# Transposing DMAs in place of TensorE transposes for the experts' input rows, in a fused attention and mixture-of-experts kernel

**Trace summary.** The page is one execution under the profiler, slowest core; times in us unless marked ns, Lnnn a source line. Parts: engine busy times, 40 slices in busy tenths (PEclk is TensorE's granted clock), DMA queues, the critical chain, the costliest instruction groups (busy, mean ns, idle before and its releaser), DMA issues.

```text
span 1950.4 us, 31199 instructions; the slowest of 8 cores (1940.5 to 1950.6 us)
## 1 busy us (share of the span) xinstructions
PE 1847.7 (95%) x10105; PEld 894.7 (46%) x10304; DVE 1276.7 (65%) x2229; ACT 813.6 (42%) x2233; POOL 220.7 (11%) x213
## 2 busy tenths in 40 slices
PE   4998569999999999999999999999999999999999
PEld 2443334544445544454444544454444544445444
DVE  2758658863678646886468746786467864587644
ACT  3446455521355343553435434444335534263200
POOL 4631211200002000120001100020000200011000
PEclk9999868999999999999999999999999999999999
DMA  8996974766363565436544384544745364633443
GB/s 277 342 334 132 131 136 120 189 168 237 130 186 118 155 233 166 137 131 193 196 151 152 109 259 151 158 146 123 246 166 151 117 191 158 170 109 130 143 153 136
DMA packets 98250, 332.97 MB, mean 171 GB/s; under 512 B 56480, under 2 KB 56480, under 8 KB 65056
## 3 DMA queue, kind: packets, MB, share of 16 engines
q1 hardware_dynamic: 92864, 284.04, 45.0%
q0 software_dynamic: 5232, 46.94, 10.7%
HBM read 303.97 MB, written 48.23 MB: 181 GB/s over the span
## 4 chain that ended last, share of the span: by engine, by line
PE 86%; DVE 4%; issue 4%; ACT 2%; DMA 2%; SPq 1%; DVEq 1%; POOL 1%; ACTq 0%; POOLq 0%
PE bank L395 42%; PE bank L454 15%; PE bank L436 5%; PE bank L540 5%; PE bank L638 5%; PE bank L486 5%; PE bank L619 2%; PE bank L576 2%; PE bank L606 1%; SPq L269 1%; PE bank L561 1%; PE bank L603 1%; DVE F L983 1%; PE bank L653 1%; DMA xs<-wall 1%
## 5 line engine op out<-in xcount | busy, mean ns | idle before, releaser
L395 PE MATMUL bank<-we,h2T 128*128 128x512 bf16 x3974 | 922.8, 379 | 9.6 <-DVE gat L1177 1.7
L950 DVE SCALAR_TENSOR_TENSOR xs<-bank,gat,xs 128x512 f32<-128x512 f32 x512 | 384.0, 750 | 351.6 <-PE bank L395 350.8
L395 PEld LDWEIGHTS bank<-we,h2T 128*128 128x128 bf16 x4096 | 387.0, 98 | 427.2 <-issue 11.1
L323 POOL TENSOR_TENSOR F<-F,sml 128x512 bf16<-128x512 bf16 x128 | 132.9, 1039 | 1415.4 <-DVE sml L1072 1415.4
L454 PE MATMUL bank<-F,wm 128*128 128x512 bf16 x1253 | 277.7, 380 | 4.2 <-ACT R L753 2.7
L835 ACT ACTIVATE F<-bank,sml 128x128 bf16<-128x128 f32 x512 | 181.2, 367 | 99.2 <-DVE sml L1064 98.2
L454 PEld LDWEIGHTS bank<-F,wm 128*128 128x128 bf16 x1280 | 125.4, 98 | 154.9 <-issue 5.3
L753 ACT ACTIVATE R<-bank,cpfs 128x512 f32<-128x512 f32 x64 | 43.9, 686 | 156.2 <-DVE F L983 122.5
L826 ACT ACTIVATE F<-bank 64x128 bf16<-64x128 f32 x224 | 61.2, 273 | 111.7 <-PE bank L619 109.5
L991 DVE SCALAR_TENSOR_TENSOR R<-R 128x512 f32<-128x512 f32 x64 | 48.0, 749 | 89.9 <-ACT R L759 89.9
L1045 DVE TENSOR_SCALAR kt<-bank,cphs 64x512 bf16<-64x512 f32 x128 | 89.6, 738 | 25.5 <-PE bank L561 23.1
(11 more groups left out here) (131 smaller groups left out, 1878.4 us busy)
## 6 DMA issues: line engine op xcount, KB each, us to landing
we<-wscr SPq DMA_DIRECT2D x128, 1024.0 KB, 5.8
wm<-wscr SPq DMA_DIRECT2D x84, 1024.0 KB, 5.4
wscr<-wall POOLq DMA_DIRECT2D x16, 1024.0 KB, 13.6
out<-xs SPq DMA_DIRECT2D x32, 512.0 KB, 7.8
xs<-wall POOLq DMA_DIRECT2D x14, 1024.0 KB, 9.8
xs<-x SPq DMA_DIRECT2D x7, 2048.0 KB, 8.7
we<-wall POOLq DMA_DIRECT2D x14, 1024.0 KB, 10.3
wscr<-wm SPq DMA_DIRECT2D x6, 1024.0 KB, 19.3
```

The source lines that it names most:

```text
L323: gp.tensor_tensor(pb[j % 3][:, :].rearrange("p (g n) -> p g n", n=128), pb[j % 3][:, :].rearrange("p (g n) -> p g n", n=128), sml[:, RS + ...
L395: mm = pe.matmul(b[:, :], hT[:, kc * 512 + tb * 128:kc * 512 + (tb + 1) * 128], we[ui % NE][:, kc * 512:(kc + 1) * 512], start=(kc == 0), ...
L950: v.scalar_tensor_tensor(dst, bk[6 + k % 2][:, :], gat[(t - 1) % 2][:, tb * 8 + e:tb * 8 + e + 1], dst, OP.mult, OP.add).then_inc(v_ec, 1)
```

**Starting point.**

| | before |
|---|---|
| time, median of 3 runs | 1953.08 us (1952.2 to 1954.05) |
| span of the profiled execution | 1950.4 us (cores 1940.5 to 1950.6 us) |
| TensorE busy, matmuls | 1847.7 us, 95% of the span |
| VectorE busy | 1276.7 us, 65% |
| ScalarE busy | 813.6 us, 42% |
| chain that ended last | PE 86%, DVE 4%, issue 4%, ACT 2%, DMA 2% |
| transposing DMAs | 48 issues, median 5.1 us to landing |

**Reference program.**

```python
def _rmsnorm(x, gamma):
    return gamma * x * jax.lax.rsqrt(jnp.mean(x * x, axis=-1, keepdims=True) + EPS)
...
h = _rmsnorm(x, gamma1)
q = (h @ Wq + bq).reshape(b, t, H, HD)
kv = ((h @ Wdown + bdown) @ Wup + bup).reshape(b, t, H, 2 * HD)
k, v = jnp.split(kv, 2, axis=-1)
att = jnp.einsum('bthd,btgd->bthg', q, k) / np.sqrt(HD).astype(np.float32)
att = jax.nn.softmax(att, axis=-1)
out = jnp.einsum('bthg,btgd->bthd', att, v).reshape(b, t, D)
x = x + (out @ Wo + bo)
h2 = _rmsnorm(x, gamma2)
gate = jax.nn.softmax(h2 @ Wg + bg, axis=-1)
combined = jnp.einsum('btd,edf,bte->btf', h2, We, gate)
return x + combined
...
x = x + _L0_attn_ref(_layernorm(x, axis=-1), ...)
x = x + _L0_ffn_ref(_layernorm(x, axis=-1), ...)
```

**Modification.** In the second tile and all later ones (t from 1) TensorE's 32 transposes (`t3`) are gone. SyncE issues four transposing DMAs, one for each 128 rows, from `tm` to `h2T`, placed in its program behind the next tile's `s_t1` transposes and five expert pieces after `wo`. VectorE waits for all four and multiplies the eight chunks of `h2T` by gamma2 in place (`g2mul`), one piece ahead of the gate. The gate comes nine pieces after `wo` without a break, where it was seven, the transposes, and two. The number of pieces behind the gate is the same. The first tile keeps its transposes.

```diff
--- before.py
+++ after.py
@@ -25,10 +25,11 @@
 NE = 3
 NEC = 64
 
-A_WIN, A_ABV, A_WOUT, A_T2, A_S0, A_WO, A_T3, A_GATE = 2, 4, 8, 1, 3, 2, 7, 2
+A_WIN, A_ABV, A_WOUT, A_T2, A_S0, A_WO, A_GATE = 2, 4, 8, 1, 3, 2, 9
+A_H2 = 5
 A_ATT = 34
-A_END = NEC - (A_WIN + A_ABV + A_WOUT + A_T2 + A_S0 + A_ATT + A_WO + A_T3 + A_GATE)
-A_END1 = NEC - (A_S0 + A_ATT + A_WO + A_T3 + A_GATE)
+A_END = NEC - (A_WIN + A_ABV + A_WOUT + A_T2 + A_S0 + A_ATT + A_WO + A_GATE)
+A_END1 = NEC - (A_S0 + A_ATT + A_WO + A_GATE)
 
 
 def _act_set_id(nc, funcs):
@@ -148,7 +149,8 @@
     v_nb3, v_t3, v_gm, v_gt = sem("v_nb3"), sem("v_t3"), sem("v_gm"), sem("v_gt")
     v_st1, v_nm1, v_ec, v_xu = sem("v_st1"), sem("v_nm1"), sem("v_ec"), sem("v_xu")
     g_set, g_pn = sem("g_set"), sem("g_pn")
-    s_t1, s_t2, s_wd, g_wd = sem("s_t1"), sem("s_t2"), sem("s_wd"), sem("g_wd")
+    s_t1, s_t2, s_t3 = sem("s_t1"), sem("s_t2"), sem("s_t3")
+    s_wd, g_wd = sem("s_wd"), sem("g_wd")
 
 
     def opair(j, hl, r):
@@ -283,7 +285,14 @@
                     sync.wait_ge(a_l1a, (t + 1) * 4 + b + 1)
                     sync.dma_start(out=F1[:, :].rearrange("p (k n) -> p k n", n=TT)[:, :, b * 128:(b + 1) * 128],
                                    in_=tm1[:, b * D:(b + 1) * D], transpose=True).then_inc(s_t1, 16)
-            ec(t, A_T3 + A_GATE + (A_END1 if t == 1 else A_END))
+            ec(t, A_H2)
+            if t == 1:
+                sync.wait_ge(s_cv[10], 16)
+            for b in range(NB):
+                sync.wait_ge(a_h2, t * 4 + b + 1)
+                sync.dma_start(out=h2T[t % 2][:, :].rearrange("p (k n) -> p k n", n=TT)[:, :, b * 128:(b + 1) * 128],
+                               in_=tm[:, b * D:(b + 1) * D], transpose=True).then_inc(s_t3, 16)
+            ec(t, A_GATE - A_H2 + (A_END1 if t == 1 else A_END))
         sync.wait_ge(s_o[0], 64 * 3)
         sync.wait_ge(s_o[1], 64 * 3)
         sync.wait_ge(s_o[2], 64 * 2)
@@ -641,17 +650,16 @@
                                    start=(kc == 0), stop=(kc == NCH - 1))
                 mm.then_inc(p_wo, 1)
 
-        def t3(t):
+        def t3_first():
             for p in range(4):
                 if p == 0:
-                    pe.wait_ge(a_h2, t * 4 + 4)
+                    pe.wait_ge(a_h2, 4)
                 bb = bkb[(4, 5, 0, 1)[p]]
-                h2 = F1 if t == 0 else tm
                 for q in range(2):
                     for b in range(NB):
                         kc = 2 * p + q
                         mm = pe.transpose(bb[:, q * 512 + b * 128:q * 512 + (b + 1) * 128],
-                                          h2[:, b * D + kc * 128:b * D + (kc + 1) * 128], idb[:, :])
+                                          F1[:, b * D + kc * 128:b * D + (kc + 1) * 128], idb[:, :])
                 mm.then_inc(p_t3, 1)
 
         def gate(t):
@@ -677,7 +685,7 @@
         t2(1, range(4))
         wo(0)
         wdn(1)
-        t3(0)
+        t3_first()
         gate(0)
         for t in range(1, NT):
             if t >= 2:
@@ -693,8 +701,6 @@
             att(t)
             ec(t, A_WO)
             wo(t)
-            ec(t, A_T3)
-            t3(t)
             ec(t, A_GATE)
             gate(t)
             ec(t, A_END1 if t == 1 else A_END)
@@ -1150,16 +1156,22 @@
             v.tensor_tensor(sml[:, NB3:NB3 + 4], sml[:, n2:n2 + 4], sml[:, RU:RU + 4],
                             OP.mult).then_inc(v_nb3, 1)
 
-        def t3(t):
+        def t3_first():
             for kc in range(NCH):
                 if kc % 2 == 0:
-                    v.wait_ge(p_t3, t * 4 + kc // 2 + 1)
-                if t < 2 and kc == 0:
-                    v.wait_ge(s_cv[9 + t], 16)
+                    v.wait_ge(p_t3, kc // 2 + 1)
+                if kc == 0:
+                    v.wait_ge(s_cv[9], 16)
                 bb = bkb[(4, 5, 0, 1)[kc // 2]]
-                v.tensor_scalar_mul(h2T[t % 2][:, kc * 512:(kc + 1) * 512],
+                v.tensor_scalar_mul(h2T[0][:, kc * 512:(kc + 1) * 512],
                                     bb[:, (kc % 2) * 512:(kc % 2 + 1) * 512],
                                     cpf[:, C_G2 + kc:C_G2 + kc + 1]).then_inc(v_t3, 1)
+
+        def g2mul(t):
+            v.wait_ge(s_t3, 64 * t)
+            for kc in range(NCH):
+                hs = h2T[t % 2][:, kc * 512:(kc + 1) * 512]
+                v.tensor_scalar_mul(hs, hs, cpf[:, C_G2 + kc:C_G2 + kc + 1]).then_inc(v_t3, 1)
 
         def gate(t):
             v.wait_ge(p_gate, t + 1)
@@ -1234,11 +1246,11 @@
                 for b in range(NB):
                     ec(t, 1)
                     xu(t, (b,))
-                ec(t, A_T3 - 2 - NB)
+                ec(t, A_GATE - 3 - NB)
             else:
-                ec(t, A_T3 - 2)
-            t3(t)
-            ec(t, A_GATE)
+                ec(t, A_GATE - 3)
+            g2mul(t)
+            ec(t, 1)
             gate(t)
             ec(t, (A_END1 if t == 1 else A_END) - 1)
             ec(t, 1)
```

**Predicted.** TensorE was taken to set the time. Removed transposes, idle time and clock loss in six tiles, and tile eight's idle time summed as -12.5 + 6 x (11 + 3) + 2 = +74 us, giving 2027 us, range 1985 to 2050.

**After the run.** The kernel now needs 3.1% more time.

| | before | after |
|---|---|---|
| time, median | 1952.64 us (4 runs, 1952.03 to 1954.05) | 2015.53 us (4 runs: 2011.5, 2013.7, 2017.37 and 2317.02) |
| ratio after / before | | 1.0309, 95% interval 1.0291 to 1.0327 |
| spans of the cores, profiled execution | 1940.5 to 1950.6 us | 1997.0 to 2015.8 us |
| mean granted TensorE clock of a core | 0.982 to 0.988 | 0.968 to 0.973 |
| transposing DMAs | 48 | 76 |

A forecast was written before the change was run, and what follows sets the result against it.

The forecast's parts named there:

- Idle time per tile: At the gate: late transposing transfers and multiplies leave TensorE idle about 11 us in tiles two to seven, 2 in tile eight.
- Clock: After idle time at the gate: a dip in granted clock loses about 2 to 4.5 us a tile, taken as 3 us.
- Removed transposes: On TensorE: 1.79 us of transposes go in each of seven tiles, 12.5 us in all.
- The other side: At the gate: issues overlap the earlier set, transfers land before the ninth piece ends, giving 1941 us; chance of faster 0.05.

**Why the prediction was right in direction and size, and where its sum was off.**

The forecast was 2027 us (1985 to 2050); the kernel took 2015.5, and 2011.5 to 2017.4 in three of its four runs.

- **The main cause of the slowdown** is that the experts' rows reach the gate late: TensorE idles 53 to 59 us a core in seven tiles. On the slowest core the gate of a middle tile starts 23.5 us behind the output projection, where the pieces ahead of it end after 15.5. The SyncE queue and the DMA engines are full there (0.89 to 1.18 of their share): 2 MB of weights, the next tile's four transposing transfers (9.74 us of issues), an expert load, and then the new four (8.20 us, and 3.2 us to land). The prediction let the new set start 11.4 us behind the projection, and it started after 10.9. In the last tile, where no set of a next tile stands ahead, the same transposing transfers were in time on seven of eight cores.
- **What makes it late was split by plain copies in place of the transposing transfers** (median core, 1946 to 1951 us before, 2002 after). Plain copies in pieces of 256 bytes: 1993 to 1996. The same bytes in rows of 2048: 1965 to 1971. 256-byte pieces with the experts' set ahead of the other: 1969 and 1975. Both: 1951 to 1953. So in this stand-in order and small pieces are nearly all of it, and transposing as such adds about 7 us; how much the order is worth with the transposing transfers themselves was not run. The Trainium skill, page "DMA: Bandwidth & Descriptors", section "Why small descriptors are slow (HBM only)", says that transfers from SBUF to SBUF do not suffer the penalty of small pieces. The runs do not bear that out beside weight loads: the two sets held the queue 7.3 and 6.6 us in 256-byte pieces, 3.2 and 3.9 in rows of 2048, the last paced by ScalarE.
- **Idle time per tile, forecast 11 us in six tiles and 2 in the last**: on the slowest core 9.4 us on average (13.6, 10.6, then 7.8 to 8.3) and 3.0. The terms: last issue at 17.8 us behind the projection and not 19.6, 3.2 us to landing where the forecast took 4.5, multiplies 2.19 us. In tile two the set was issued from 13.0 us behind the projection and held the queue 11.6 us; why was not tried.
- **Clock, forecast 3 us in six tiles, 18 us**: 13.6 us on that core, from 2.53 to 4.2 us behind the gate and up to 1 us in the next product, with the granted clock at 0.50 from the idle time into the next tile. With 33 matmuls run in place of the idle time the gate was as late, but those 4.2 us went back to 2.53, and the median core gained 4 to 12 us. The Trainium skill, page "TensorE: Matmul & The Clock Gate", section "What's actually happening", describes the low level as the default that activity lifts; the trace agrees, with 0.50 after idle time and 1.00 again in the next tile.
- **Removed transposes, forecast 12.5 us**: 11.3.
- **The sum was closer than its terms.** Idle time and clock were forecast at 86 us and took 72.7 on the slowest core; 4.8 us elsewhere that the sum did not have, and 1.2 us less from the transposes, made up part of that. That part is luck.
- **The other side was priced wrongly.** The prediction gave 1941 us for the case in which "everything lands before the ninth piece ends". It left out that the multiplies stand behind the eighth piece's eviction in VectorE's program. With the transfers in time the gate still waited 1.4 us a tile, in the last tile of the changed kernel as with plain copies, and that is nearly all of the 1.62 us that the change saves: 0.25 us a tile is left. With plain copies in time 1951 to 1953 us were measured on the median core, no gain.
- **Missed**: there is a loss beyond the gate's wait. On the slowest core waits for the attention's transposing set grew from 1.1 to 6.4 us. And with plain copies and a gate that does not wait, because it reads the rows of the tile before, the median core took 1972 us and not 1934 (1946 less the 12.5 of the transposes). In the tile read there the output store landed 13.7 us after SyncE began to wait for it (8.3 us in the changed kernel), and TensorE then waited 4.0 us for the weights behind it. Full DMA engines (0.99 to 1.08 of their share) fit that, but no run tries it, and the rest of the loss stays open. The run like it with the multiplies placed otherwise gave 1973 to 1976.

**What to carry to other kernels.**

Before work is moved from a busy engine to DMA, write down what stands ahead of it in the issuing queue at that moment, and how many bytes are in flight, and compare the landing with the consumer's start. Count the whole chain to the consumer, with the place of each link in its engine's program: here 2.19 us of multiplies behind the eighth of nine pieces took back 1.4 of the 1.6 us saved by themselves. A late arrival on the bounding engine was paid twice here, 59.1 us as idle time and 13.6 us as clock on the slowest core.

**What the runs showed of the hardware.**

- Copies from SBUF to SBUF of 256 KB each in pieces of 256 bytes hold the issuing queue nearly as long as transposing ones: over all cores a median of 7.6 us (next tile's set) and 6.5 us (experts' set) for four against 9.7 and 8.5, with single issues of up to 5.1 us. In rows of 2048 bytes the next tile's set took a median of 2.6 us.
- With plain copies in time for the gate, its wait of 1.4 us left the clock alone in 33 of the 35 tiles (three to seven, all cores) that had it: 2.53 us from the gate to the next product. In the other two it was 4.17 us, and in one of them, read in windows, the granted clock was 0.50 from 1 to 3 us behind the wait. In tile eight of the changed kernel's slowest core, 2.98 us of idle time were followed by a clock of 0.68 and 0.50 in the next windows of 2 us. With waits this short the clock fell behind the wait and not in it.
- In place in SBUF, a multiply of 128x512 bf16 took 0.347 us on VectorE, and 0.475 us out of PSUM.
